# Down products a turn later, another order in the first turn, and gate mix and decay product in two row tiles

**Trace summary.** One profiled execution on the slowest core, in us unless ns is written; L12 is line 12 of the kernel. 1 busy time (PEld: TensorE's weight loads), 2 busy tenths in 40 slices (PEclk: granted clock), 3 DMA queues, 4 the chain that ended last, 5 costly groups with the idle time before them and its releaser, 6 DMA issues. The chain is left out here.

```text
span 238.4 us, 4299 instructions
## 1 busy us (share of the span) xinstructions
PE 222.3 (93%) x1606; PEld 184.5 (77%) x1606; DVE 134.3 (56%) x327; ACT 83.9 (35%) x183; POOL 96.9 (41%) x105
## 2 busy tenths in 40 slices
PE   7999997798999999999999999899989989999992
PEld 5668675586668777996778889898778889868992
DVE  2199996734575466365984773445368634345333
ACT  2125752512239212413268324321252343112520
POOL 1073464876384222146941356231034536002441
PEclk9999999958999999999999999999999999999998
DMA  6993000000010000000011000000003000000101
GB/s 179 395 417 110 0 0 4 0 0 0 4 58 31 3 0 0 4 0 3 0 44 44 0 3 3 0 4 1 0 0 78 13 3 0 0 3 1 44 3 44
DMA packets 4932, 8.92 MB, mean 37 GB/s; under 512 B 592, under 2 KB 3248, under 8 KB 4528
## 3 DMA queue, kind: packets, MB, share of 16 engines
q1 hardware_dynamic: 4496, 8.39, 10.0%
q10 hardware_dynamic: 416, 0.25, 0.4%
HBM read 7.60 MB, written 1.05 MB: 36 GB/s over the span
## 5 line engine op out<-in xcount | busy, mean ns | idle before, releaser
L423 POOL TENSOR_TENSOR kq<-kq,wdec 128x256 f32<-128x256 f32 x28 | 25.7, 918 | 51.9 <-PE even_pair L1237 24.2
L633 ACT ACTIVATE sg<-bank,wsu 128x256 f32<-128x256 f32 x32 | 15.2, 474 | 48.7 <-PE bank L1358 48.7
L451 POOL TENSOR_TENSOR h_lo<-h,h_hi 128x256 fp32r<-128x256 f32 x24 | 17.5, 730 | 15.9 <-ACT h_hi L648 15.7
L798 DVE TENSOR_TENSOR rq<-rq,wdec 128x256 f32<-128x256 f32 x28 | 13.1, 466 | 18.3 <-PE even_pair L1237 10.0
L948 DVE SCALAR_TENSOR_TENSOR h<-bank,wsu,sg 128x256 f32<-128x256 f32 x24 | 11.6, 482 | 17.6 <-ACT sg L633 17.5
L1358 PE MATMUL bank<-xh_hi,wu_lo 128*128 128x256 f32 x64 | 19.9, 312 | 0.2 <-DVE xh_lo L940 0.2
L1237 PEld LDWEIGHTS even_pair<-rq,kq 64*128 64x128 f32 x256 | 15.6, 187 | 4.9 <-DVE rq L798 2.1
L772 DVE SCALAR_TENSOR_TENSOR mixed<-bank,vec,xx 128x256 f32<-128x256 f32 x32 | 13.8, 474 | 9.4 <-PE bank L1147 5.9
L1358 PE MATMUL bank<-xh_hi,wg_lo 128*128 128x256 f32 x64 | 18.9, 295 | 0.0
L1237 PE MATMUL even_pair<-rq,kq 64*128 64x64 f32 x256 | 17.7, 277 | 1.1 <-issue 0.7
L1358 PE MATMUL bank<-xh_lo,wg_hi 128*128 128x256 f32 x64 | 18.1, 283 | 0.0
(11 more groups left out here) (174 smaller groups left out, 555.5 us busy)
## 6 DMA issues: line engine op xcount, KB each, us to landing
wdownT<-wdown_dram SPq DMA_DIRECT2D x1, 1024.0 KB, 7.0
wup<-wup_dram SPq DMA_DIRECT2D x1, 1024.0 KB, 9.4
wgate<-wgate_dram SPq DMA_DIRECT2D x1, 1024.0 KB, 11.4
xtok<-xtok_dram SPq DMA_DIRECT2D x4, 256.0 KB, 3.5
xT<-xT_dram SPq DMA_DIRECT2D x3, 257.0 KB, 3.8
out_dram<-outs SPq DMA_DIRECT2D x3, 256.0 KB, 2.2
const<-const_dram SPq DMA_DIRECT2D x1, 417.0 KB, 7.7
xT<-xT_dram SPq DMA_DIRECT2D x1, 256.0 KB, 3.7
```

The lines of the kernel that those rows point to most:

```text
L423: nc.gpsimd.tensor_tensor(kk, kk, ww, ALU.mult).then_inc(k_scaled, 1)
L451: nc.gpsimd.tensor_tensor(hs[1][:, it], h[:, it % HB], hs[0][:, it].bitcast(F32), ALU.subtract).then_inc(hl_ready, 1)
L633: nc.scalar.activation(sg[:, it % 2], half(UG_BANK[it % 2], 1), ACT.Silu, scale=wsu[:, IT + it:IT + it + 1]).then_inc(silu_ready, 1)
L798: nc.vector.tensor_tensor(qq, qq, ww, ALU.mult).then_inc(q_scaled, 1)
```

**Timings so far.**

| | before |
|---|---|
| median of three runs | 240.07 us (240.05 to 242.67) |
| the profiled execution, its span | 240.22 us, 238.4 us |
| PE busy (matmul) | 222.3 us, 93% |
| DVE, POOL, ACT busy | 134.3, 96.9, 83.9 us |
| decay product, line 1163, sixteen records in all | 4.5 us |

**Task.**

```python
z = tanh((x + xx * maa_x) @ w1)                      # xx = shifted - x; 5 groups of 32
mix[f] = z[:, f] @ w2[f]                             # f = w, k, v, r, g
x_f = x + xx * (maa_f + mix[f])
r, k, v, g = x_r @ W_r.T, x_k @ W_k.T, x_v @ W_v.T, silu(x_g @ W_g.T)
w = exp(-exp(tanh(x_w @ dw1) @ dw2 + decay))         # dw1: 256x64, dw2: 64x256
out_t = r_t @ (u * k_t v_t + S);  S = k_t v_t + w_t * S      # 4 heads of 64
y = layernorm(x + (groupnorm(out) * gamma + beta) * g @ W_o.T)
h = fwht(y * su_ug) -> silu(h @ W_gate.T * s_g) * (h @ W_up.T * s_u)   # 1024 wide
result = layernorm(y + fwht(h * su_dp) @ W_down.T * s_dp)
```

**Modification.** The gate mix and the decay product each run as two matmuls in two row tiles, whose halves go to two different banks; for this their weights and inputs lie twice over the partitions. Round 1's and round 2's down products, now both whole in fp32, move into the turn after; round 3's is cut between turn 3 and the time after the last rotation, and the `keep_warm` matmuls of the last two turns are dropped. In the first turn levels 5 and 6 precede the products that stood before them, the exponential's table is loaded by a small activation of its own, and `rotate_down(0)` moves behind the first chunk. The diff, cut to its core:

```diff
-Z_BANK_2 = 3
-MIX_BANK = {"w": 6, "k": 1, "r": 0, "v": 7, "g": 5}
+Z_BANK_2 = 7
+MIX_BANK = {"w": 6, "k": 1, "r": 0, "v": 7}
 DEC1_BANK = 6
-DEC2_BANK = 0
+DEC2_BANKS = [(0, 6), (0, 7), (0, 6), (0, 6)]
+GATE_BANKS = [(5, 2), (7, 3), (5, 4), (5, 7)]
...
+XH_BANK = 2
+DOWN_BANK = {1: FFN_BANK, 2: FFN_BANK, 3: KT_BANK}
...
-        w1 = sb("w1", [P, CH, 5 * DMIX])
+        w1 = sb("w1", [P, CH, 6 * DMIX])
         w2 = sb("w2", [P, C])
-        w2g = sb("w2g", [DMIX, C])
-        dw1 = sb("dw1", [P, CH, DDEC])
-        dw2 = sb("dw2", [DDEC, C])
+        w2g = sb("w2g", [CH * DMIX, P])
+        dw1 = sb("dw1", [P, CH, CH * DDEC])
+        dw2 = sb("dw2", [CH * DDEC, P])
...
-        y = sb("y", [P, J, C])
+        y_of = sb("y", [P, 3, J, C])
...
-        res2 = sb("res2", [P, J, C])
+        res2 = res
+        outs = wdownT[:, 0:J]
...
-        h_whole = wup[:].rearrange("p c (i t) -> p (c i) t", t=TG)
+        h_whole = {r: w[:].rearrange("p c (i t) -> p (c i) t", t=TG) for r, w in ((1, wup), (2, wgate))}
...
+            def second_turn(g):
                 for n in range(7):
                     scale_k(g, n)
-                    if g > 1 and n >= 3:
+                group_rsqrt(g)
+                for i in range(5):
+                    mix_add(g + 2, i)
+                rsqrt1(g)
+            def third_turn(g):
+                for n in range(7):
+                    scale_k(g, n)
+                for q in range(2):
+                    split_low(wd, wdown, wd_hi_ready, q + 1, wd_lo_ready, q)
+                group_rsqrt(g)
+                split_low(wd, wdown, wd_hi_ready, 3, wd_lo_ready, 2)
+                rsqrt1(g)
+                split_low(wd, wdown, wd_hi_ready, 4, wd_lo_ready, 3)
+                rsqrt2(g - 1)
...
+            def exp_table():
+                act.wait_ge(z_tanh, 2)
+                nc.scalar.activation(sg[0:DMIX, 0, 0:2], ztg[0:DMIX, 0:2], ACT.Exp)
...
                 decay_tanh(1)
+                exp_table()
+                rectangles(0, 5)
                 k_out(1)
-                rectangles(0, 5)
                 rectangles(0, 6)
+                decay_exp(1)
                 kT_out(0)
-                decay_exp(1)
                 decay(1)
...
                 silu(g, 6)
+                kT_out(g)
                 silu(g, 7)
-                kT_out(g)
-                wd_high(4, 0, IT // 2)
                 square(g)
                 z(g + 2)
-                wd_high(4, IT // 2, IT)
                 affine(g)
...
                 token_mix(2)
+                state(0, 0)
                 scale_down(0)
-                state(0, 0)
                 mix(1, 4)
...
                 mix(2, 3)
+                mix(2, 4)
                 y_butterfly(1)
-                mix(2, 4)
...
-                    if 2 <= n <= 4:
+                    if 2 <= n <= 3:
                         scale_down(n - 1)
                 swiglu(g, 6)
+                token_mix(g + 2)
+                state(g, 0)
                 swiglu(g, 7)
-                state(g, 0)
-                token_mix(g + 2)
+                scale_down(3)
                 group_norm(g)
                 state(g, 1)
                 mix(g + 2, 0)
                 group_norm_apply(g)
                 mix(g + 2, 1)
-                residual2(g)
                 mix(g + 2, 2)
                 gate(g)
                 mix(g + 2, 3)
-                moments2(g, res2, res2_ready)
                 mix(g + 2, 4)
-                norm2(g, res2)
                 residual1(g)
...
                 moments1(g, halves(WO_BANK))
-                residual2(g)
                 norm1(g, halves(WO_BANK))
+                if g == G - 1:
+                    residual2(g - 1)
                 y_butterfly(g + 1)
+                if g < G - 1:
+                    residual2(g - 1)
...
             x_low(G)
-            moments2(G - 1, res2, res2_ready)
+            moments2(G - 2, res2, res2_ready)
             for it in range(IT):
                 swiglu(G, it)
                 if it == 1:
+                    norm2(G - 2, res2)
+                    residual2(G - 1)
+                elif it == 3:
+                    moments2(G - 1, res2, res2_ready)
+                elif it == 5:
                     norm2(G - 1, res2)
...
                 for c in range(CH):
-                    last = nc.tensor.matmul(bank[z_bank(g)][0:DMIX, TG:2 * TG], w1[:, c, P:P + DMIX], xxx[:, c],
-                                            start=c == 0, stop=c == CH - 1)
+                    last = nc.tensor.matmul(bank[z_bank(g)][0:CH * DMIX, TG:2 * TG], w1[:, c, P:],
+                                            xxx[:, c], start=c == 0, stop=c == CH - 1)
                 last.then_inc(z_psum, 1)
...
             def mix_gate(g):
...
                     pe.wait_ge(mixed_ready, 5 + 4)
                 elif g == 2:
                     pe.wait_ge(v_ready, 2)
+                    pe.wait_ge(r_ready, 2)
+                    pe.wait_ge(ruk_ready, 2)
+                elif g == 3:
+                    pe.wait_ge(wd_ready, 4)
                 for c in range(CH):
-                    last = nc.tensor.matmul(half(mix_bank(g, "g"), c), w2g[:, c * P:(c + 1) * P], ztg[:], start=True,
-                                            stop=True, tile_position=(0, 0))
+                    lo, hi = c * DMIX, (c + 1) * DMIX
+                    last = nc.tensor.matmul(half(GATE_BANKS[g][c], 0), w2g[lo:hi, :], ztg[lo:hi, :], start=True, stop=True,
+                                            tile_position=(lo, 0))
+                    if c == 0:
+                        last.then_inc(mix_psum, 1)
                 last.then_inc(mix_psum, 1)
...
             def dec2(g):
                 pe.wait_ge(dec1_tanh, g + 1)
-                pe.wait_ge(mixed_ready, 5 * g + 3)
+                pe.wait_ge(mixed_ready, 5 * g + (4 if g == 1 else 3))
                 for c in range(CH):
-                    last = nc.tensor.matmul(half(DEC2_BANK, c), dw2[:, c * P:(c + 1) * P], tdec[:], start=True, stop=True)
-                last.then_inc(dec2_psum, 1)
+                    lo, hi = c * DDEC, (c + 1) * DDEC
+                    last = nc.tensor.matmul(half(DEC2_BANKS[g][c], 0), dw2[lo:hi, :], tdec[lo:hi, :], start=True, stop=True,
+                                            tile_position=(lo, 0)).then_inc(dec2_psum, 1)
...
-                    pe.wait_ge(res2_ready, r)
                 for c in range(CH):
                     for j in range(J):
-                        last = nc.tensor.transpose(bank[yT_bank(r)][:, c * TG + j * Q:c * TG + (j + 1) * Q],
-                                                   y[:, j, c * P:(c + 1) * P], ident)
+                        last = nc.tensor.transpose(bank[NT_BANK][:, c * TG + j * Q:c * TG + (j + 1) * Q],
+                                                   y(r)[:, j, c * P:(c + 1) * P], ident)
                 last.then_inc(yT_psum, 1)
             def rotate_x(r):
                 pe.wait_ge(yu_ready, r + 1)
-                if r == 1:
-                    pe.wait_ge(mixed_ready, 5 * 2 + 4)
-                nc.tensor.matmul(bank[FFN_BANK][:], had, yu[:].rearrange("p c t -> p (c t)"), start=True,
+                nc.tensor.matmul(bank[XH_BANK][:], had, yu[:].rearrange("p c t -> p (c t)"), start=True,
                                  stop=True).then_inc(xh_psum, 1)
             def up_gate(r, it, first=0, end=12):
...
                 if first == 0 and j == 0:
                     pe.wait_ge(wd_ready, IT // 2)
+                    pe.wait_ge(res2_ready, r)
                 for it in range(first, end):
                     if j == 0:
                         pe.wait_ge(h_ready, IT * r + it + 1)
-                    last = nc.tensor.matmul(half(FFN_BANK, j), h_whole[:, it, j * Q:(j + 1) * Q], wdown[:, it],
+                    last = nc.tensor.matmul(half(DOWN_BANK[r], j), h_whole[r][:, it, j * Q:(j + 1) * Q], wdown[:, it],
                                             start=it == 0, stop=it == IT - 1)
...
                 level(0, 4)
                 dec1(1)
+                level(0, 5)
                 channels(1, "k", k_psum)
-                level(0, 5)
+                level(0, 6)
                 dec2(1)
-                level(0, 6)
-                rotate_down(0)
                 k_transpose(0, True)
                 chunk(0, 0, True)
+                rotate_down(0)
                 mix_gate(1)
                 chunk(0, 1, True)
...
-                    if 1 <= n <= 3:
+                    if 1 <= n <= 2:
                         rotate_down(n)
-                up_gate(g, 7)
                 k_transpose(g, False)
                 chunk(g, 0, False)
-                down_whole(g, 0)
+                up_gate(g, 7)
+                rotate_down(3)
                 chunk(g, 1, False)
                 z(g + 2)
-                down_whole(g, 1, 0, 3)
                 mix_tiled(g + 2)
-                down_whole(g, 1, 3)
                 norm_transpose(g)
                 mix_gate(g + 2)
```

(120 more changed lines are left out.)

54 lines of the change are left out of this document (27 added, 27 removed).

**After the run.** The edit saved 4.0% of the run time.

| | before | after |
|---|---|---|
| median of four runs each | 240.06 us | 230.86 us |
| the profiled execution, its span | 240.22 us, 238.4 us | 230.84 us, 229.0 us |
| ratio, with its 95% interval | | 0.9596 (0.9535 to 0.9657) |

What follows compares the result with a forecast made beforehand. TensorE, busy for 93% of the span, was taken as the bound. The sum 6.4 - 1.8 + 4.5 + 4.5 - 3.5, about 10 us less, led to 230.5 us, between 226 and 236.5.

Steps and rivals of the forecast that it cites:

- The mechanism: Whole kernel: TensorE's busy stream sets the time, which changes by what it loses and gains, less the waits that open.
- the tiled products' 5.3 and 4.5 us: TensorE's cost before the change: gate mix 5.3 us in four groups, decay product 4.5 us.
- the first turn's order: First turn: closes the 1.63 us exponential wait and a shorter key-input wait, spares most of the slow stretch; about 4.5 us.
- The two row tiles: Gate mix and decay product: tiles overlap, so two should halve their time, about 4.5 us off the two together.
- The later down products: Moved down products fill the waits of dropped fillers: 6.4 us gained, less 1.8 and 3.5 us.
- dropped `keep_warm`: Last two turns: 26 of the group's 34 filler records go, worth 6.4 us.
- round 2's whole product: Round 2's down product: 48 fp32r matmuls, about 5.8 us, become 16 fp32 ones, 7.6 us; 1.8 us more.
- new waits: Losses of 3.5 us: 3 us of bare waits in turn 1, 0.5 us of vector work in the last round.
- The bare waits of the second turn: Prediction's turn 1: without 7.6 us of filler, the next mix's tanh and group norm's chain stand bare; 3 us lost.
- The last round: End of kernel: vector work with another layer norm in it costs 0.5 us more.

**Why the prediction came out right in its time, and where its steps missed.**

The forecast was 230.5 us, 226 to 236.5; measured were 230.86. The mechanism, a TensorE stream that loses idle time and work, held for the idle time and for the clock behind it; for the work saved by the tiles it mostly did not. The terms of the sum were off, two of its gains too small and one too large, and their errors cancelled: that the total came within 0.4 us is luck. (The sum as written, 10.1 us off 240.07, gives 230.0, and half of the tiled products' 5.3 and 4.5 us would be 4.9 and not 4.5.)

**The main cause is the first turn's order.** Put alone into the kernel before, it took 233.94 us where the kernel before took 240.08: 6.1 of the 9.2 us. The forecast gave it 4.5. About half of it is TensorE's clock: with the 1.63 us wait for the decay's exponential filled by matmuls whose result nothing reads, and nothing else changed, the kernel before took 237.08 us, and the work behind that wait went from 8.55 us at a mean granted clock of 0.60 to 5.56 us at 1.00. Unedited executions agree: two of the nineteen of the kernel before kept a mean granted clock of 1.00 and took 236.68 and 236.88 us, where the median was 239.98. The other half is two waits that closed, 1.63 us for the exponential and 1.22 us for the key's input. The second, in the kernel before:

```profile
37.32 1.99 PE L1182 MATMUL bank<-x_k,W_k 128*128 128x256 f32 x8 [1.22 <-POOL x_k L410]
```

In the changed kernel level 5 of the score matrix runs while GpSimd makes that input, and the key product starts at 36.95 without a wait. The wait for the exponential closed by two moves that were not run apart: ScalarE loads the exponential's table earlier, and the exponential no longer stands behind the copy of the transposed keys, which had to wait for TensorE. ScalarE in the kernel before:

```profile
44.93 0.59 ACT L600 COPY kT<-bank 128x512 f32<-128x512 f32 x1 [1.77 <-PE bank L1253]
45.53 1.28 ACT L542 ACT_TABLE_LOAD   x1
46.83 0.84 ACT L542 ACTIVATE edec<-bank,vec 128x256 f32<-128x256 f32 x2
```

and in the changed kernel, where the first activation serves only to load the table:

```profile
36.23 1.28 ACT L567 ACT_TABLE_LOAD   x1
...
40.88 0.84 ACT L561 ACTIVATE edec<-bank,vec 128x256 f32<-128x256 f32 x2 [0.24 <-PE bank L1206]
```

The exponential ran at 46.83 behind the copy and a table load of 1.28 us; now it runs at 40.88, ahead of the copy, and the load lies at 36.23, where ScalarE in the kernel before was idle. The Trainium skill, page "ScalarE: Activation LUTs", section "What ACT_TABLE_LOAD costs", states about 1283 ns for such a load and about 1380 ns of drain beside it; the trace agrees on the load with 1.28 us and shows no such drain, since the exponential starts 1.31 us after the copy ahead of it ends (45.52 to 46.83).

**The two row tiles: the step that missed.** The forecast took 4.5 us off for gate mix and decay product by halving the busy time of both. On TensorE each of the eight went from about 1.05 to 0.63 us from start to start, 8 x 0.42 = 3.4 us; part of the 4.5 was a gate mix at half clock, which belongs to the order. The Trainium skill, page "TensorEngine Tiling (Array Packing)", section "Theoretical Speedup", has up to 2x for a contraction of 64 rows or fewer; the trace agrees as far as "up to" goes, 1.05 to 0.63. But little of the 3.4 us shows at the end: with both back in one row tile the changed kernel took 232.02 us (ratio to before 0.9726, 0.9609 to 0.9844, against 0.9596, 0.9535 to 0.9657), 1.2 us by the medians and not clear of zero, and the first turn ended 0.27 us later. Six of the eight lie in that turn and the loading ahead of it, 2.5 us; most of it went into waits, the largest, 0.57 us, for the group norm's factor, which GpSimd starts at 49.7 us with or without tiles, behind its weight splits. The two in the second turn cannot be read, since the clock there differed between the two profiled executions. The forecast counted busy time on the bound engine as time of the kernel, in a stretch where another engine's queue came last.

**The later down products.** The forecast had 6.4 us of dropped `keep_warm`, 1.8 us more for round 2's whole product and 3.5 us of new waits, 1.1 us gained. With order and tiles undone they gained 2.6 us (237.36 against 239.98, ratio 0.9889, 0.9839 to 0.9939). So order, 6.1, and down products, 2.6, make up 8.7 of the 9.2 us. Added one after another, the order gives 6.1 us (240.08 to 233.94), the down products with it 1.9 more (to 232.02, the changed kernel without tiles) and the tiles 1.2 (to 230.86). The three terms inside were not run apart. What the trace shows is that the `keep_warm` group fell from 34 records to 8, and that at the ends of the third and the fourth turn, where the fillers stood and the moved products stand now, the rotation waits at most 0.23 us.

**The bare waits of the second turn** were expected, at 3 us. They measured 0.74 us for the tanh and 1.55 us for the group norm, and the clock fell behind them: the output product took 3.47 us where 1.89 is its time at full clock. With matmuls whose result nothing reads in both waits, the turn ended 2.4 us sooner. The term was thus about 4.7 us in the profiled execution, not 3. It changes with the clock from execution to execution: at a mean of 0.984 the changed kernel took 230.84 and 230.87 us, at 0.995 it took 228.09.

**The last round** was given 0.5 us for VectorE's extra layer norm. It grew by 1.75 us, because half of round 3's down product moved into it: 24 matmuls at 0.12 us, 2.9 us, against 1.5 us of dropped `keep_warm`. Only 0.4 us of it is a wait for VectorE.

Open are the tiles' worth, 0.5 to 1.2 us by differences of medians, though the intervals allow nothing and also several us, and the worth of the second turn's filler in the median: the intervals of both runs overlap that of the changed kernel. The moves that make up the order were not run one by one either.

**What to carry to other kernels.**

Work saved on the bound engine counts only up to the next wait: before halving a product, look at which engine's queue ends the wait behind it, since here, in the first turn, 2.5 us of saved products moved the turn's end by 0.27 us. A wait of one or two microseconds on TensorE can cost more than its length, because the clock behind it can fall; fill it with any matmul first to see what the clock alone is worth, 3.0 us here, and then close it by reordering. When several parts change together, run each alone: the right total came from terms too small, the order at 4.5 us for 6.1 and the down products at 1.1 for 2.6, and one too large, the tiles at 4.5 for about 1.

**What the runs showed of the hardware that was not expected.**

Behind an idle time of 1.63 us in a stretch that was otherwise dense, with another of 1.22 us some ten microseconds earlier, the granted clock fell: 0.60 in the mean over the 8.55 us behind it, so much of that stretch ran at 1.2 GHz, the lower of the two levels. Behind waits of 0.74 and 1.55 us in the second turn it fell too (0.66 over ten microseconds), and in both places fillers that computed nothing kept it at 1.00 in the profiled executions. It does not fall behind every such wait. With the old order put back into the changed kernel, TensorE again waited 1.63 us for the exponential and the 5.57 us behind that ran at 1.00; the slow rows, 0.58 over 4.10 us, had come before, behind waits of 1.17 and 1.08 us. What decides it, no run here shows. The Trainium skill, page "TensorE: Matmul & The Clock Gate", section "What's actually happening", describes two levels, 1.2 and 2.4 GHz, and says that activity releases the throttle; the rows agree, 2.07 us for a gate mix behind the wait and 1.13 us with the filler.
